# A transformer layer on one core: the first two chunks' projections as three fp32r products, x's first quarter in two loads, and a new order of work

**Profiler page.** How to read it: one execution, slowest core, us unless ns; L and a number is a source line. 1 busy time by engine, 2 the same in 40 slices (tenths; PEclk the granted TensorE clock), 3 DMA queues, 4 the chain that set the end, 5 groups by cost and what they waited for, 6 DMA issues and landing times.

```text
span 103.0 us, 2270 instructions
## 1 busy us (share of the span) xinstructions
PE 96.9 (94%) x688; PEld 86.1 (84%) x688; DVE 88.7 (86%) x292; ACT 79.2 (77%) x192; POOL 61.3 (60%) x94
## 2 busy tenths in 40 slices
PE   0999799999999999999999999999999999999990
PEld 0778466658999998988998898998999999999980
DVE  1299959899988998989999999998988998989821
ACT  0575999999979999999997578964854865687830
POOL 6050668277452049779999989675466634452560
PEclk9999999999999999999999999999999999999999
DMA  1993000000000000000000001011000000000022
GB/s 35 329 286 96 3 0 0 0 10 0 0 0 0 0 6 0 0 0 0 25 0 10 6 0 51 0 51 32 25 0 0 25 25 6 0 0 0 29 76 86
DMA packets 6493, 3.12 MB, mean 30 GB/s; under 512 B 912, under 2 KB 6480, under 8 KB 6480
## 3 DMA queue, kind: packets, MB, share of 16 engines
q1 hardware_dynamic: 5568, 2.43, 8.3%
q10 hardware_dynamic: 912, 0.54, 1.7%
HBM read 1.92 MB, written 1.05 MB: 29 GB/s over the span
## 4 chain that ended last, share of the span: by engine, by line
PE 85%; ACT 8%; issue 2%; POOL 1%; DVE 0%; POOLq 0%; DVEq 0%; ACTq 0%
PE shared L1099 15%; PE shared L989 15%; PE shared L1114 11%; PE gate L1036 7%; PE scores L998 4%; PE scores L1000 3%; PE scores L999 3%; PE shared L1013 3%; PE shared L1027 3%; PE gate L998 3%; PE up L1000 3%; PE up L998 3%; PE gate L999 2%; PE gate L1000 2%; PE up L999 2%
## 5 line engine op out<-in xcount | busy, mean ns | idle before, releaser
L444 POOL TENSOR_TENSOR h_norm<-h_sb,h_stat 128x352 f32<-128x352 f32 x15 | 11.8, 789 | 13.2 <-DVE h_stat L765 12.5
L1099 PE MATMUL shared<-v_wo,p_T 128*128 128x128 f32 x144 | 18.7, 276 | 0.0
L1099 PEld LDWEIGHTS shared<-v_wo,p_T 128*128 128x128 f32 x144 | 17.4, 192 | 0.8 <-issue 0.5
L452 POOL TENSOR_TENSOR h_q<-h_round,h_stat 128x352 f32<-128x352 f32 x15 | 12.0, 803 | 5.5 <-DVE h_round L777 5.5
L623 ACT ACTIVATE p_sb<-scores,neg_max 128x128 f32<-128x128 f32 (+7 forms) x16 | 12.0, 748 | 3.6 <-DVE neg_max L812 3.6
L812 DVE TENSOR_REDUCE neg_max<-scores 128x1 f32<-128x128 f32 (+7 forms) x16 | 12.0, 752 | 2.2 <-PE scores L1069 2.2
L1114 PE MATMUL shared<-w_T,h_T 128*128 128x128 f32 (+1 forms) x96 | 13.3, 276 | 0.0
L538 ACT ACTIVATE p_T<-shared 128x512 f32<-128x512 f32 (+3 forms) x24 | 11.6, 493 | 1.9 <-PE shared L989 1.8
L1114 PEld LDWEIGHTS shared<-w_T,h_T 128*128 128x128 f32 (+1 forms) x96 | 12.1, 191 | 0.1
L989 PE MATMUL shared<-ident,p_sb 128*128 128x128 f32 x72 | 11.6, 274 | 0.0
L1036 PE MATMUL gate<-ident,ident_bf 128*128 128x256 bf16 x42 | 7.8, 371 | 2.5 <-POOL mask L436 2.5
(11 more groups left out here) (152 smaller groups left out, 279.9 us busy)
## 6 DMA issues: line engine op xcount, KB each, us to landing
x_sb<-in_L_attn_x_dram SPq DMA_DIRECT2D x4, 256.0 KB, 3.8
out_dram<-z_sb SPq DMA_DIRECT2D x16, 64.0 KB, 1.6
w_raw<-in_L_ffn_w_down_dram ACTq DMA_DIRECT2D x1, 176.0 KB, 4.0
w_raw<-in_L_ffn_w_gate_dram ACTq DMA_DIRECT2D x1, 128.0 KB, 3.5
w_raw<-in_L_ffn_w_up_dram ACTq DMA_DIRECT2D x1, 128.0 KB, 3.9
wq_sb<-in_L_attn_Wq_dram SPq DMA_DIRECT2D x1, 64.0 KB, 3.6
wk_sb<-in_L_attn_Wk_dram SPq DMA_DIRECT2D x1, 64.0 KB, 3.8
wv_sb<-in_L_attn_Wv_dram SPq DMA_DIRECT2D x1, 64.0 KB, 3.9
```

Source lines behind the costliest of these rows:

```text
L444: pool.tensor_tensor(by_block(q.norm[j]), by_block(q.src[j]), spread(q.stat[j][2], n), ALU.mult).then_inc(q.normed_done, 1)
L452: pool.tensor_tensor(by_block(q.q[j]), by_block(q.rounded[j]), spread(q.stat[j][3], n), ALU.mult).then_inc(q.quantised_done, 1)
L1099: mm = pe.matmul(z_bank[:, :d], p_T[:, p % 2, k * P:(k + 1) * P], v_wo[:, order[p] // per_batch * per_batch + k, :], start=(k == 0), stop= ...
```

**Timings so far.**

| what | before |
|---|---|
| median of three runs | 104.06 us (104.01 to 104.08) |
| the profiled execution, its own time | 104.79 us |
| its span in the profile | 103.0 us |
| TensorE matmul busy | 96.9 us (94%) |
| TensorE weight load busy | 86.1 us (84%) |
| VectorE busy | 88.7 us (86%) |
| ScalarE busy | 79.2 us (77%) |
| GpSimd busy | 61.3 us (60%) |
| chain of waits, TensorE's share | 85% |
| chain of waits, ScalarE's share | 8% |
| Wq and Wk landed, by the start of the ScalarE work that waits for them | 5.39 and 6.16 us |
| TensorE warm-up matmuls begun in 2.5 to 4 us, and in 8 to 9 us | 8 and 9 |
| last GpSimd addition (tile 14) ends | 100.55 us |
| last VectorE addition for a store (tile 15) ends | 100.62 us |
| the last seven stores on the SyncE queue, first issue to end of the last issue | 96.12 to 101.39 us |

**Computes.**

```python
xn = _layernorm(x)
# attention
q = relu(xn @ Wq + bq); k = relu(xn @ Wk + bk); v = relu(xn @ Wv + bv)
e = einsum('bqd,bkd->bqk', q, k) / sqrt(D) - 10000 * causal
attn = softmax(e)
attention = relu((attn @ v) @ Wo + bo)
# feed-forward, every operand through fp4_quant_dequant
h = silu(fp4_linear(xn, w_gate)) * fp4_linear(xn, w_up)     # inner width 352
out = x + attention + fp4_linear(h, w_down)
```

**Patch.**

- All four chunks are now projected by three fp32r products; before, chunks 2 and 3 were. Their high parts are two more ScalarE evictions and their low parts two more GpSimd subtractions.
- The three low parts of q and k that VectorE made (`lows`) are made by GpSimd.
- The first load of x (256 KB on the SyncE queue) becomes two of 128 KB, the second at the head of ScalarE's queue.
- The warm-up is 17 matmuls instead of 36, and `bridge` puts 5, 4 and 3 more behind the steps of the layer norm's root.
- The bound on the scores (`sum_bound`) comes ahead of the first transposes; chunk 1's transposes come ahead of chunk 0's projections.
- Tile 14 is finished by VectorE from PSUM, as tile 15 was, and stored from ScalarE's queue.
- The order of work on every engine is new; its first and last lines stand below.

```diff
-WARM_UP = 36
+WARM_UP = 17
...
-    highs = [("kT", 0), ("kT", 1), ("qT", 1), ("wgT", 0), ("wuT", 0), ("kT", 2), ("kT", 3), ("qT", 2), ("qT", 3)]
-    lows = [("k", 0), ("q", 1), ("k", 1)]
-    pool_lows = [("k", 2), ("k", 3), ("q", 2), ("q", 3)]
+    highs = [("kT", 0), ("kT", 1), ("qT", 1), ("wgT", 0), ("wuT", 0), ("qT", 2), ("kT", 2), ("kT", 3), ("qT", 3)]
+    lows = []
+    pool_lows = [("k", 0), ("k", 1), ("q", 1), ("q", 2), ("k", 2), ("k", 3), ("q", 3)]
-    pool_outs = [0, 2, 1, 3, 4, 5, 6, 7, 8, 11, 12, 10, 13, 9, 14]
+    pool_outs = [0, 3, 2, 1, 5, 4, 6, 7, 8, 11, 12, 10, 13, 9]
     dve_outs = []
-    fused_outs = [15]
-    split_qkv = [2, 3]
+    fused_outs = [14, 15]
+    act_outs = [14]
+    split_qkv = [0, 1, 2, 3]
     attn_highs = ['qT', 'kT', 'vT']
     attn_lows = ['qT', 'kT', 'vT']
-    out_order = [0, 2, 1, 3, 4, 5, 6, 7, 8, 11, 12, 10, 13, 9, 14, 15]
+    out_order = [0, 3, 2, 1, 5, 4, 6, 7, 8, 11, 12, 10, 13, 9, 14, 15]
...
-            load_x(0)
+            sp.dma_start(x_sb[:, 0:2, :], x_rows[:, 0:2, :]).then_inc(x_loaded[0], 16)
             load_x(1)
             sp.dma_start(wq_sb[:, :], wq).then_inc(attn_weights_loaded["qT"], 16)
...
             for t in out_order:
+                if t in act_outs:
+                    continue
...
-            low_attn("qT"); low_attn("kT"); low_attn("vT"); square_biases(); normalise(w_quant, 0)
-            normalise(x_quant, 0); normalise(w_quant, 1); normalise(w_quant, 2); bound_scores()
-            dequantise(w_quant, 0); dequantise(x_quant, 0); normalise(x_quant, 1); dequantise(w_quant, 1); low_xq(0)
-            dequantise(x_quant, 1); dequantise(w_quant, 2); low_xq(1); normalise(h_quant, 0); low_xn(2)
...
+            low_attn("qT"); low_attn("kT"); square_biases(); bound_scores(); low_xn(0); normalise(w_quant, 0)
+            low_attn("vT"); low_xn(1); normalise(x_quant, 0); normalise(w_quant, 1); low_qk("k", 0)
+            normalise(w_quant, 2); dequantise(x_quant, 0); low_qk("k", 1); low_qk("q", 1); dequantise(w_quant, 0)
+            normalise(x_quant, 1); dequantise(w_quant, 1); low_xq(0); dequantise(w_quant, 2); dequantise(x_quant, 1)
+            low_xq(1); normalise(h_quant, 0); dequantise(h_quant, 0); normalise(h_quant, 1); low_xn(2)
...
+            act.dma_start(x_sb[:, 2:PER_CHUNK, :], x_rows[:, 2:PER_CHUNK, :]).then_inc(x_half_loaded, 16)
...
-            high_attn("qT"); take_root(0); high_attn("kT"); high_attn("vT"); take_root(1); load_exp_table()
-            empty_gram(); scale_bias(); layer_norm(4); empty_qkv("xnT", 0); layer_norm(5); layer_norm(6)
-            magic(w_quant, 0); layer_norm(7); empty_qkv("qT", 0); empty_qkv("kT", 0); empty_qkv("xnT", 1)
-            high("kT", 0); empty_bound(); magic(x_quant, 0); exp(0); empty_qkv("vT", 0); empty_qkv("kT", 1)
-            empty_p(0, 0); high("kT", 1); magic(w_quant, 1); exp(1); empty_qkv("qT", 1); empty_w(0); empty_p(1, 0)
...
+            take_root(0); high_attn("qT"); high_attn("kT"); take_root(1); empty_gram(); load_exp_table()
+            empty_bound(); scale_bias(); high_attn("vT"); empty_qkv("xnT", 0); layer_norm(4); layer_norm(5)
+            layer_norm(6); layer_norm(7); empty_qkv("xnT", 1); empty_qkv("kT", 0); empty_qkv("qT", 0); high("kT", 0)
+            empty_qkv("vT", 0); exp(0); magic(x_quant, 0); empty_qkv("kT", 1); empty_qkv("qT", 1); high("kT", 1)
+            exp(1); empty_qkv("vT", 1); empty_p(0, 0); magic(w_quant, 0); high("qT", 1); exp(2); empty_z(0)
+            empty_xq(0); magic(w_quant, 1); empty_p(1, 0); exp(3); empty_p(2, 0); empty_w(0); empty_z(1)
...
+            for t in act_outs:
+                if t in pool_outs:
+                    act.wait_ge(out_done, pool_outs.index(t) + 1)
+                elif t in fused_outs:
+                    act.wait_ge(fused_out_done, fused_outs.index(t) + 1)
+                else:
+                    act.wait_ge(dve_out_done, dve_outs.index(t) + 1)
+                act.dma_start(out_rows[:, t, :], z_sb[:, t, :]).then_inc(stored, 16)
...
+                if t == 2:
+                    dve.wait_ge(x_half_loaded, 16)
...
-            tile_stats(0); tile_stats(1); tile_stats(2); mean_and_variance(0); tile_stats(3); tile_stats(4)
-            mean_and_variance(1); mean_and_variance(2); mean_and_variance(3); mean_and_variance(4); tile_stats(5)
-            tile_stats(6); tile_stats(7); rstd_step(0, 0); mean_and_variance(5); mean_and_variance(6)
-            mean_and_variance(7); rstd_step(0, 1); rstd_step(1, 0); rstd_step(0, 2); weight_max(0); rstd_step(0, 3)
-            block_scales(w_quant, 0); rstd_step(0, 4); rstd_step(1, 1); rstd_finish(0); rstd_step(1, 2)
...
+            tile_stats(0); tile_stats(1); tile_stats(2); tile_stats(3); mean_and_variance(0); mean_and_variance(1)
+            mean_and_variance(2); mean_and_variance(3); tile_stats(4); rstd_step(0, 0); tile_stats(5)
+            mean_and_variance(4); rstd_step(0, 1); mean_and_variance(5); tile_stats(6); tile_stats(7)
+            rstd_step(0, 2); mean_and_variance(6); mean_and_variance(7); rstd_step(0, 3); rstd_step(1, 0)
+            rstd_step(0, 4); rstd_step(1, 1); rstd_finish(0); rstd_step(1, 2); layer_norm(0); layer_norm(1)
+            layer_norm(2); rstd_step(1, 3); layer_norm(3); rstd_step(1, 4); tile_stats(8); rstd_finish(1)
...
-            dequantise(h_quant, 15); add_ffn(13); add_ffn(14); add_down(15); add_ffn(15)
+            normalise(h_quant, 15); invert_sum(14); row_max(15); add_magic(h_quant, 15); invert_sum(15)
+            take_magic(h_quant, 15); dequantise(h_quant, 15); add_ffn(13); add_down(14); add_down(15); add_ffn(14)
+            add_ffn(15)
...
+            def bridge():
+                pe.wait_ge(root_done, 1)
+                keep_busy(5)
+                pe.wait_ge(rstd_steps[0], 3)
+                keep_busy(4)
+                pe.wait_ge(rstd_steps[0], 5)
+                keep_busy(3)
...
-            gram(); fill_qkv("xnT", 0); keep_busy(6); fill_qkv("qT", 0); fill_qkv("kT", 0); fill_qkv("xnT", 1)
-            sum_bound(); score(0); fill_qkv("vT", 0); fill_qkv("kT", 1); turn_p(0, 0); score(1); fill_qkv("vo", 0)
-            fill_qkv("qT", 1); fill_weights("wgT", 0); turn_p(1, 0); score(2); attend(0); fill_qkv("vT", 1)
-            attend(1); fill_xq(0); score(3); turn_p(2, 0); fill_qkv("vo", 1); fill_weights("wuT", 1); score(4)
-            turn_p(3, 0); attend(2); fill_xq(1); attend(3); score(5); turn_p(4, 0); turn_p(4, 1); gate_up(0)
...
-            down(11); turn_p(14, 0); score(15); down(12); turn_h(14); attend(14); turn_p(15, 0); down(13)
-            turn_h(15); attend(15); down(14); down(15)
+            gram(); bridge(); sum_bound(); fill_qkv("xnT", 0); keep_busy(6); fill_qkv("xnT", 1); fill_qkv("kT", 0)
+            fill_qkv("qT", 0); fill_qkv("vT", 0); score(0); fill_qkv("kT", 1); fill_qkv("qT", 1); score(1)
+            fill_qkv("vT", 1); fill_qkv("vo", 0); turn_p(0, 0); score(2); fill_qkv("vo", 1); attend(0); fill_xq(0)
+            score(3); turn_p(1, 0); turn_p(2, 0); fill_weights("wgT", 0); attend(1); score(4); turn_p(3, 0)
+            fill_weights("wuT", 1); attend(2); attend(3); score(5); turn_p(4, 0); fill_weights("wdT", 2)
...
+            turn_p(12, 0); score(14); down(12); attend(12); turn_p(14, 0); turn_h(13); score(15); attend(13)
+            attend(14); turn_p(15, 0); down(13); turn_h(14); turn_h(15); attend(15); down(14); down(15)
```

More of the change, by code:

```diff
@@ L81, in layer_kernel @@
     fills = [
[11 rows of a table removed]
-        ("down", 13), ("hT", 15), ("z", 15), ("down", 14), ("down", 15),
[11 rows of a table added]
+        ("z", 15), ("down", 14), ("down", 15),
     ]
@@ L103, in layer_kernel @@
     magics = [
-        ("w", 0), ("x", 0), ("w", 1), ("x", 1), ("w", 2), ("h", 0), ("h", 1), ("x", 2), ("h", 2), ("x", 3),
-        ("h", 3), ("h", 4), ("h", 5), ("h", 6), ("h", 7), ("h", 8), ("h", 9), ("h", 10), ("h", 11), ("h", 12),
+        ("x", 0), ("w", 0), ("w", 1), ("w", 2), ("x", 1), ("h", 0), ("h", 1), ("h", 2), ("h", 3), ("x", 2),
+        ("h", 4), ("h", 5), ("x", 3), ("h", 6), ("h", 7), ("h", 8), ("h", 9), ("h", 10), ("h", 11), ("h", 12),
         ("h", 13), ("h", 14), ("h", 15),
@@ L225, in layer_kernel @@
         x_loaded = [sem(f"x_loaded{c}") for c in range(chunks)]
+        x_half_loaded = sem("x_half_loaded")
         ffn_weights_loaded = [sem(f"ffn_weights_loaded{n}") for n in range(3)]
@@ L294, in __init__, with normed @@
                 self.quantised_done = sem(f"{kind}_quantised_done")
-        def normed(engine, c):
-            own = range(c * PER_CHUNK, (c + 1) * PER_CHUNK)
+        def normed(engine, c, own=None):
+            own = own or range(c * PER_CHUNK, (c + 1) * PER_CHUNK)
             by_act = [act_norms.index(t) + 1 for t in own if t in act_norms]
@@ L510, in _ @@
[L510 to L519, removed]
@@ new lines, in _ @@
+            low_xq(1); normalise(h_quant, 0); dequantise(h_quant, 0); normalise(h_quant, 1); low_xn(2)
```

(134 more changed lines are left out.)

34 lines of the change are left out of this document (removed), and 22 rows, old and new, of the table fills.

**Effect.** The edit cost 0.84% of the run time.

| what | before | after |
|---|---|---|
| time | 104.03 us (six runs) | 105.08 us |
| ratio, 95% interval | | 1.0084 (1.0047 to 1.0122) |
| profiled execution, its own time and span | 104.79 us, 103.0 us | 106.86 us, 105.1 us |

The change makes the kernel 0.8% slower. The 105.08 us are the median of the three executions of the changed kernel in which TensorE's clock was granted in full all the way; in the three others, the profiled one among them, it fell for some microseconds and the time was 106.86 to 107.71 us.

The account below looks back on a forecast made before the run. TensorE was taken to bound the kernel from about 25 us, alternating with ScalarE before that. Sum: 104.06 - 1.1 - 0.4 + 0.6 - 0.3 = 102.9 us, range 101.9 to 104.2 us.

Parts of the forecast that it names:

- TensorE's work: Six projections of chunks 0 and 1 go from plain fp32 to three fp32r products: 1.1 us less on TensorE.
- The start: Shorter warm-up and smaller first load: first transposes 0.5 to 1.0 us sooner, of which 0.4 us was counted as arriving.
- ScalarE's two evictions: Two added high-part evictions, 0.60 us each, where ScalarE is full: half of the 1.2 us shows, +0.6 us.
- The last store: At the end, store 14 moves to ScalarE's queue, so the last store leaves some 0.3 us earlier.
- VectorE loses three subtractions, which is off the path: Taking three subtractions from VectorE was claimed to be off the path; no time was counted for it.
- GpSimd has room: GpSimd, busy 3.04 of 4 and 3.74 of 5 us, was claimed to have room; no time was counted.
- The way to the other side that I named: Shorter warm-up leaves TensorE slow into first products and ScalarE's 1.2 us show whole: about 104.6 us; slower had chance 0.15.

**Why the prediction was wrong.**

The forecast was 102.9 us; the changed kernel takes 105.08. The best measure of its terms is the old kernel with the shorter warm-up alone (103.80 us) against the changed kernel with 26 instead of 6 constant matmuls behind chunk 0's transposes, which keeps its clock at full (104.80 us): the changed kernel is 1.0 us slower, and both profiled executions are typical of their kernel.

- **TensorE's work, forecast as -1.1 us: right in kind, too large.** From the start of a projection to the start of what follows, the six plain ones take 0.86 to 0.96 us, 5.3 us in all, and the six split ones 0.68 to 0.78 us, 4.5 us in all. That is 0.8 us less. A product takes 0.23 us behind another of its kind, as I had it, but 0.31 us where it is the first behind other matmuls.
- **The start, forecast as -0.4 us: the step that failed.** The first transposes did begin earlier, as forecast (8.73 us, against 9.23 us with the shorter warm-up alone and 9.36 and 9.75 us in two profiles of the old kernel), and the shorter warm-up alone is worth 0.2 to 0.3 us. But I had let the wait behind chunk 1's transposes and GpSimd's subtraction take away only a part of this gain. It took more than all of it: chunk 0's first projection begins at 12.48 us, against 10.58 us in the old kernel with the shorter warm-up.
- **ScalarE's two evictions, forecast as +0.6 us: the same step once more.** I priced the split by the time that its evictions keep ScalarE busy, and halved that. Chunk 0's second eviction delays chunk 1's transposes by 0.3 to 0.5 us, so the price fits that time; what counts is that evictions, subtraction and normalisation stand one behind another ahead of TensorE's next work.
- **The last store, forecast as -0.3 us: not settled.** From the start of the last matmul to the end of the span are 3.0 us in three profiles of kernels with the old end, and 2.6 us in this one and three others with the new end. Three more variants with the new end took 3.0 to 3.2 us, the old end with the split alone 4.1 us, and no run changed the end alone.

The main cause of the outcome: **between chunk 0's transposes and TensorE's next useful work lie 2.9 us in the changed kernel (9.20 to 12.06 us) and 0.85 us in the old kernel with the shorter warm-up (9.73 to 10.58 us), 2.0 us more, because both things that TensorE could do next come late.** Chunk 0's projections wait for a second eviction (0.5 us of ScalarE) and the GpSimd subtraction (1.3 us), which ends at 11.84 us. Chunk 1's transposes, which the new order puts ahead of them, wait for four tiles that ScalarE normalises behind the two evictions, until 12.01 us. These 2.0 us, less 0.8 us of work, 0.5 us of earlier start and 0.4 us at the end, leave 0.3 of the measured 1.0 us; the other 0.7 us are small waits later, not traced one by one.

Each of the two is enough by itself. The split alone, put into the old kernel, makes a stretch of 3.0 us (9.70 to 12.74 us) and takes 107.10 us, some 3 us more than the old kernel (ratio 1.0277), although TensorE has less work; 2.0 us of this are there when the last matmul starts. With chunk 0 back in plain fp32 and the new order kept, the stretch was still 2.4 us and the kernel took 105.55 us. So the extra time is not the split's or the order's alone, and how it divides between them is not shown: both chunks in plain fp32 in the unchanged new order was not run.

Two more sentences of the prediction fell. "VectorE loses three subtractions, which is off the path": with the three given back to VectorE in the new order the kernel took 106.56 us, 1.8 us more than without them (104.80 us). Between 12 and 24 us VectorE is already busy for 10.8 us in the latter, so it has little room. "GpSimd has room": that was read from the old kernel, busy for 3.04 of 4 and 3.74 of 5 us. In the new one GpSimd works without a pause from 13.9 to 23.4 us and carries the chain of waits, though TensorE misses only 0.2 us of that stretch. The subtraction that VectorE does in 0.68 us takes GpSimd 1.3 us. The Trainium skill, GPSIMD Engine Reference, in its elementwise cycle accounting, puts a two-input addition at about twice VectorE's time, and the trace agrees with 1.9.

The way to the other side that I named, a TensorE left slow by the shorter warm-up, did not happen: that warm-up alone made the old kernel faster, at a mean granted clock of 0.996 or more. The first products did run slowly in the profiled execution of the changed kernel (and the mean granted clock was below full in three of six), but behind the hole and not behind the warm-up.

My first explanation after the result fell too. I took TensorE's hole for a fault of order that plain fp32 for chunk 0 would close. With chunk 0 in plain fp32 and its k and q projections in the hole, the kernel took 106.32 us; with both chunks in plain fp32 and the same order, 106.17 us. In both, chunk 1's normalised rows came later (at 13.64 against 12.01 us in the second), TensorE was idle for 1.26 us ahead of chunk 1's transposes instead, and the work of VectorE and GpSimd hangs on these rows. Moving only k ahead of chunk 1's transposes, with the split kept, delayed chunk 1's low part by 0.80 us and cost 0.8 us. In the orders that were tried the split and its order of work go together, and neither can be judged with the other's projections. What stays open: whether some order makes the split pay on these chunks. None was tried that brings chunk 1's normalised rows earlier, for instance by taking the four layer norms from ScalarE.

**What to carry to other kernels.**

In a stretch where the engine that bounds a kernel on average waits, a saving on it must first outweigh what it adds to the wait: here 0.8 us of matmul work against 2.0 us of waiting. Price such a change by the chain from its input to its output there (here two evictions, 1.0 us, and a subtraction, 1.3 us) and not by the busy time it adds. "This engine has room" must be read for the new order of work, and from the stretch in question. When a hand-made order was fitted to one version of the work, undo a part only together with its order: here the five variants that mixed the split, the order or the place of the subtractions of both kernels took 105.55 to 107.10 us, more than either kernel at full clock.

**What the runs showed of the hardware.**

A pause of 2.25 us on TensorE, from 10.04 to 12.29 us, was followed in the profiled execution by a fall of the granted clock from 2.4 to 1.2 GHz: 0.53 on the mean of 13.4 to 17.0 us, with products of 0.43 instead of 0.23 us. Three of six executions showed a mean granted clock of 0.984 and took 106.86 to 107.71 us; the three others stayed at 1.00 and took 105.03 to 105.17. With constant matmuls in the pause all four executions stayed at 1.00; four are few beside three slow ones of six. The Trainium skill, TensorE: Matmul & The Clock Gate, in its first part, has it that the lower clock is the resting state and activity releases it; the fall behind the pause agrees, and here it came or stayed away from one execution to the next of the same kernel. A filled pause bought nothing at full clock (1.0083 of the kernel before, against 1.0084), but none of its executions was 2 us longer.
